# Per-head weights and norm factor copied to channels by transfers, layer norms in halves

**Profile.** How to read it: one execution, slowest core, us unless ns; L and a number is a source line. 1 busy time by engine, 2 the same in 40 slices (tenths; PEclk the granted TensorE clock), 3 DMA queues, 4 the chain that set the end, 5 groups by cost and what they waited for, 6 DMA issues and landing times.

```text
span 906.3 us, 11662 instructions
## 1 busy us (share of the span) xinstructions
PE 837.9 (92%) x4104; PEld 501.5 (55%) x4104; DVE 750.0 (83%) x1257; ACT 489.7 (54%) x787; POOL 99.2 (11%) x196
## 2 busy tenths in 40 slices
PE   6887757999999999999999999899999999998896
PEld 3344434664756466555655475555655576656444
DVE  6998998899998998899989997799989994464132
ACT  4975763975378524846396635856387535201400
POOL 2020011000210022001210122001200021001001
PEclk9998788999999999999999999999999999999898
DMA  9370142053403360243305530135304440220040
GB/s 330 127 140 1 47 93 47 24 131 79 94 1 82 96 117 12 74 110 71 70 1 144 135 71 1 38 88 111 68 24 105 82 94 0 55 62 13 0 105 23
DMA packets 36894, 67.17 MB, mean 74 GB/s; under 512 B 3811, under 2 KB 19430, under 8 KB 36838
## 3 DMA queue, kind: packets, MB, share of 16 engines
q1 hardware_dynamic: 29782, 40.88, 16.6%
q0 software_dynamic: 6912, 25.17, 14.7%
q10 hardware_dynamic: 144, 0.39, 0.1%
HBM read 20.29 MB, written 4.19 MB: 27 GB/s over the span
## 4 chain that ended last, share of the span: by engine, by line
PE 48%; DVE 25%; ACT 10%; issue 9%; DMA 6%; POOL 2%; SPq 0%; ACTq 0%; DVEq 0%; POOLq 0%
PE ps L868 7%; PE ps L877 7%; PE ps L893 6%; PE ps L751 5%; DVE sc L2516 4%; PE ps L833 4%; DMA acc<-sq 4%; PE ps L667 4%; PE ps L684 3%; DVE sc L2508 2%; PE ps L735 2%; PE ps L546 2%; DVE zc L2437 2%; ACT x L1665 2%; PE ps L810 1%
## 5 line engine op out<-in xcount | busy, mean ns | idle before, releaser
L2516 DVE TENSOR_TENSOR_SCAN sc<-mask,sc 128x1024 f32<-128x1024 bf16 x64 | 145.0, 2278 | 0.3
L877 PE MATMUL ps<-x2t,mv 128*128 128x512 f32 x256 | 118.7, 598 | 0.7 <-DVE wb L2739 0.7
L868 PE MATMUL ps<-cum,mw 128*128 128x512 f32 x256 | 118.2, 597 | 0.0
L893 PE MATMUL ps<-up,prod 128*128 128x256 f32 x512 | 115.6, 382 | 0.3
L893 PEld LDWEIGHTS ps<-up,prod 128*128 128x128 f32 x512 | 95.8, 190 | 18.2 <-issue 4.9
L2264 POOL DMA_DIRECT2D acc<-sq x48 | 42.4, 931 | 511.2 <-ACT sq L1574 511.1
L1574 ACT ACTIVATE sq<-sc 128x1024 f32<-128x1024 f32 x48 | 50.2, 1054 | 60.9 <-DVE sc L2516 48.4
L2508 DVE TENSOR_TENSOR sc<-sc,g 128x1024 f32<-128x1024 f32 x64 | 76.7, 1212 | 4.5 <-ACT sc L1558 4.3
L877 PEld LDWEIGHTS ps<-x2t,mv 128*128 128x128 f32 x256 | 47.0, 190 | 56.1 <-issue 48.2
L868 PEld LDWEIGHTS ps<-cum,mw 128*128 128x128 f32 x256 | 46.9, 190 | 56.1 <-issue 48.9
L2437 DVE SCALAR_TENSOR_TENSOR zc<-ps,cst,zc 128x510 f32<-128x510 f32 (+2 forms) x96 | 71.0, 744 | 7.7 <-ACT zc L1485 5.2
(11 more groups left out here) (235 smaller groups left out, 1348.6 us busy)
## 6 DMA issues: line engine op xcount, KB each, us to landing
acc<-sq POOLq DMA_DIRECT2D x48, 512.0 KB, 4.9
wb<-wT SPq DMA_DIRECT2D x64, 256.0 KB, 3.9
xt<-in_x_t_dram SPq DMA_DIRECT2D x8, 512.0 KB, 5.3
xs_a<-in_x_dram SPq DMA_DIRECT2D x8, 512.0 KB, 5.6
cin<-in_ctx_dram SPq DMA_DIRECT2D x8, 512.0 KB, 4.6
out_dram<-prod SPq DMA_DIRECT2D x16, 256.0 KB, 4.1
win<-in_in_proj_dram SPq DMA_DIRECT2D x1, 544.0 KB, 6.0
prod<-in_L_ffn_V_fwd_dram SPq DMA_DIRECT2D x1, 512.0 KB, 5.6
```

Of the source, the lines that this page charges most:

```text
L868: last = mm(o, mw[:, t, br, c:c + P], cum[:, t, :], start=(t == 0), stop=(t == 1))
L877: last = mm(o, mv[:, t, br, c:c + P], x2t[:, t, :], start=(t == 0), stop=(t == 1))
L893: return mm(o, prod[:, j, q * P:(q + 1) * P], up[:, j, :], start=(j == 0 and q % 2 == 0), stop=stop)
L2516: V.tensor_tensor_scan(flat, mask[:, 0:2 * T], flat, 0.0, ALU.mult, ALU.add)\
```

**Timings so far.**

| | before |
|---|---|
| median of 3 runs | 907.18 us |
| profiled execution: time, span | 908.16 us, 906.3 us |
| mean granted TensorE clock | 0.969 |
| TensorE matmul busy | 837.9 us (92%), 4104 matmuls |
| VectorE busy | 750.0 us (83%), 1257 instructions |
| ScalarE busy | 489.7 us (54%), 787 instructions |
| GpSimd busy | 99.2 us (11%), 196 instructions |
| transfers | 67.17 MB, 36894 packets |
| chain that ended last | PE 48%, DVE 25%, ACT 10%, issue 9%, DMA 6%, POOL 2% |

**Reference program.**

```python
z = conv(x @ in_proj_w) + conv_b
x_val, x_gate = z[..., :D].reshape(b, l, K, H), silu(z[..., D:2 * D])
s_raw = z[..., -K:].reshape(b, l, K, 1)                      # one score per head
p = exp(clip(score_scale * s_raw, -20.0, 20.0))
x5 = x_val[..., None]
phi = x5 * theta
poly = w[0] + w[1] * x5 - w[2] * square(x5)
p_w = (p * time_weight)[..., None]                           # the weight, one per head
num_re, num_im, den = cumsum(p_w * poly * cos(phi)), cumsum(p_w * poly * sin(phi)), cumsum(p_w)
inv_den = 1.0 / maximum(den, 1e-4)
re, im = num_re * inv_den, num_im * inv_den
mean_sq = (sum(square(re), -1) + sum(square(im), -1)) / (2.0 * H * M)
rs = rsqrt(mean_sq[..., None] + 1e-05)                       # the factor, one per head
y = re * rs * norm_scale[:H * M] @ W_re + im * rs * norm_scale[H * M:] @ W_im
x = layernorm(x + y * x_gate @ out_proj_w)
x = layernorm(x + autocorrelation_attention(x, ctx))
x = layernorm(x + experts(x))
```

**Change tried.** The matmuls, splits and the matrix `spreads` with its load are removed. The SyncE queue gets transfers within SBUF that copy each head's row of 256 tokens to its eight channels: six a chunk for the weight (into a new tile `per`), four a chunk for the factor (into `frac`, once its last use by the angles is over). The layer norms of all three stages work in halves of a chunk (two groups of 128 tokens): the addition of epsilon and the negation of the mean move from GpSimd to VectorE, and GpSimd computes power and shift for each half. The order of the steps is new on all engines and on the queue; the listings are left out here, except for the start of the queue's.

```diff
             @staged
-            def a_spread(i, h):
-                o = free_a(i, "pe", h)
-                if is_first(i) and h == 0:
-                    pe.wait_ge(act_s, 4)
-                pe.wait_ge(*VEC_A.at(i, "plow"))
-                pe.wait_ge(*ACT_A.at(i, "phigh"))
-                spread_heads(o, psel[:, :, H:H + P] if h else pouter).then_inc(*PE_A.tick("pe", h))
-            def a_factor(i, h):
-                o = free_a(i, "fe", h)
-                pe.wait_ge(*VEC_A.at(i, "flow"))
-                pe.wait_ge(*ACT_A.at(i, "fhigh"))
-                spread_heads(o, psel[:, :, h * P:(h + 1) * P]).then_inc(*PE_A.tick("fe", h))
...
+            def per_channel(dst, src, first, b):
+                heads = src[b * HEADS + first:b * HEADS + first + dst.shape[0] // HD, :]
+                return sp.dma_start(dst[:, b * L:(b + 1) * L], heads.unsqueeze(1).broadcast_to([heads.shape[0], HD, L]))
+            def spread_scores(i, h):
+                if not is_first(i):
+                    sp.wait_ge(*VEC_A.at(i - 1, "g", h))
+                sp.wait_ge(*ACT_A.at(i, "exp"))
+                for k, quarter_ in halves(h):
+                    if h and k:
+                        continue
+                    rows_ = slice(0, P) if h else slice(k * H, (k + 1) * H)
+                    for b in range(SEQ):
+                        per_channel(per[rows_, h, :], zs, quarter_ * H // HD, b).then_inc(spread_p[h], 16)
+            def spread_factor(i, h):
+                sp.wait_ge(*ACT_A.at(i, "f"))
+                sp.wait_ge(*ACT_A.at(i, "cos", UNITS - 1))
+                for b in range(SEQ):
+                    per_channel(frac[:, h, :], den, h * P // HD, b).then_inc(spread_f[h], 16)
...
+            load_weights("u")
+            load_weights("turn")
+            load_weights("out")
+            load_weights("v")
+            spread_scores(0, 0)
+            spread_scores(0, 1)
+            load_x(1)
+            load_weights("w")
+            load_weights("x")
+            load_weights("rest")
             load_weights("r")
-            load_weights("turn")
-            load_x(1)
...
     # ScalarE: scores, factor, layer norm
                     act.wait_ge(*VEC_A.at(i - 1, "den"))
-                    act.wait_ge(*VEC_A.at(i - 1, "plow"))
+                    for h in range(2):
+                        act.wait_ge(*all_p(i - 1, h))
...
                 A(zs[:, :], zs[:, :], ACT.Exp).then_inc(*ACT_A.tick("exp"))
-                A(pair[0:NS, :], zs[:, :], ACT.Copy).then_inc(*ACT_A.tick("phigh"))
...
                 A(den[:, :], den[:, :], ACT.Exp, scale=-0.5).then_inc(*ACT_A.tick("f"))
-                A(pair[0:NS, :], den[:, :], ACT.Copy).then_inc(*ACT_A.tick("fhigh"))
...
-            def ln_apply(i, k, xs, dst, OWN, POOL):
-                act.wait_ge(*POOL.at(i, "rstd", 3))
-                for q in range(NQ):
-                    A(dst[:, q, :], xs[:, q, :], ACT.Identity, bias=rs[k][:, 2, q:q + 1], scale=rs[k][:, 1, q:q + 1])\
+            def ln_apply(i, k, n, xs, dst, OWN, POOL):
+                act.wait_ge(*POOL.at(i, "shift", n))
+                for q in range(2 * n, 2 * n + 2):
+                    A(dst[:, q, :], xs[:, q, :], ACT.Identity, bias=rs[k][:, 1, q:q + 1], scale=rs[k][:, 0, q:q + 1])\
...
     # GpSimd
+            def rstd(i, k, n, VEC, OWN):
+                q = slice(2 * n, 2 * n + 2)
+                pool.wait_ge(*VEC.at(i, "eps", n))
+                G.tensor_tensor(rs[k][:, 0, q], rs[k][:, 2, q], half_[:, q], ALU.pow).then_inc(*OWN.tick("rstd", n))
+                pool.wait_ge(*OWN.at(i, "rstd", n))
+                pool.wait_ge(*VEC.at(i, "neg", n))
+                G.tensor_tensor(rs[k][:, 1, q], rs[k][:, 3, q], rs[k][:, 0, q], ALU.mult).then_inc(*OWN.tick("shift", n))
...
     # VectorE
-            def a_split(i):
-                TT(pair[NS:2 * NS, :], zs[:, :], pair[0:NS, :].bitcast(F32), ALU.subtract)\
-            def a_factor(i):
-                TT(pair[NS:2 * NS, :], den[:, :], pair[0:NS, :].bitcast(F32), ALU.subtract)\
...
-                dve.wait_ge(*PE_A.at(i, "pe", h))
-                STT(g[:, h, :], g[:, h, :], dw[:, 0:1], ps[:, BANK_A[("pe", h)], :], ALU.add, ALU.mult)\
+                dve.wait_ge(*all_p(i, h))
+                STT(g[:, h, :], g[:, h, :], dw[:, 0:1], per[:, h, :], ALU.add, ALU.mult)\
...
-                dve.wait_ge(*PE_A.at(i, "fe", h))
+                dve.wait_ge(*all_f(i, h))
                 dve.wait_ge(*ACT_A.at(i, "silu", h))
-                TT(zc[:, 2 + h, :], zc[:, 2 + h, :], ps[:, BANK_A[("fe", h)], :], ALU.mult)\
+                TT(zc[:, 2 + h, :], zc[:, 2 + h, :], frac[:, h, :], ALU.mult)\
...
+            def layer_norm(i, k, n, xs, VEC):
                 dve.wait_ge(*VEC.at(i, "res", n))
+                q = slice(2 * n, 2 * n + 2)
+                for r in range(2 * n, 2 * n + 2):
+                    V.bn_stats(st[k][:, r, :], xs[:, r, :]).then_inc(*VEC.tick("stats", r))
+                dve.wait_ge(*VEC.at(i, "stats", 2 * n + 1))
+                V.tensor_copy(seen[:, k:k + 1], st[k][:, 2 * n, 0:1])
+                for r in range(2 * n, 2 * n + 2):
+                    V.bn_aggr(mvr[k][:, r, :], st[k][:, r, :]).then_inc(*VEC.tick("aggr", r))
+                dve.wait_ge(*VEC.at(i, "aggr", 2 * n + 1))
+                TS(rs[k][:, 2, q], mvr[k][:, q, 1], EPS, None, ALU.add).then_inc(*VEC.tick("eps", n))
+                TS(rs[k][:, 3, q], mvr[k][:, q, 0], -1.0, None, ALU.mult).then_inc(*VEC.tick("neg", n))
```

More of the change, by code:

```diff
@@ L118 @@
 ACT_B = Steps("act_b", each("xf cf", range(2)) + ["ot"] + SPEC + ["exp", "wt"] + NORM)
-POOL_B = Steps("pool_b", each("rstd", range(4)))
+POOL_B = Steps("pool_b", each("rstd shift", range(2)))
 VEC_B = Steps("vec_b", each("fold", range(4)) + each("ot", range(2)) + each("pr", range(3)) + ["heads", "ca", "cb0", "cb1", "cb2", "corr", "top", "negmax",
@@ L128 @@
 ACT_C = Steps("act_c", each("xT", range(2)) + each("h", range(4)) + ["logit", "exp", "wT"] + NORM)
-POOL_C = Steps("pool_c", each("rstd", range(8)))
+POOL_C = Steps("pool_c", each("rstd shift", range(2)))
 VEC_C = Steps("vec_c", ["cum", "max", "sub", "sum", "inv", "weight", "copies"]
               + each("cw prod", range(NJ)) + LAYER_NORM)
-BANK_A = {("zs",): 2, ("z", 0): 1, ("out", 0): 0, ("out", 1): 0, ("z", 1): 0, ("pe", 0): 2, ("pe", 1): 2,
-          ("z", 2): 1, ("z", 3): 0, ("Y", 0): 2, ("Y", 1): 0, ("S",): 1, ("fe", 0): 1, ("fe", 1): 1}
+BANK_A = {("zs",): 2, ("z", 0): 1, ("out", 0): 0, ("out", 1): 0, ("z", 1): 0,
+          ("z", 2): 1, ("z", 3): 0, ("Y", 0): 2, ("Y", 1): 0, ("S",): 1}
 H = P // 2
@@ L227, in decoder_kernel @@
         scale = column("scale")
-        spreads = sb("spreads", [P, SEQ, D + P], F32R)
-        psel, pouter = spreads[:, :, 0:D], spreads[:, :, D:D + P]
+        per = sb("per", [P, 2, T])
         win = sb("win", [P, DT, NZ * P + HEADS])
@@ L299, in decoder_kernel @@
         mvr = [sb(f"mvr{n}", [P, NQ, 2]) for n in "abc"]
-        rs = [sb(f"rs{n}", [P, 3, NQ]) for n in "abc"]
-        minus = sb("minus", [P, NQ])
+        rs = [sb(f"rs{n}", [P, 4, NQ]) for n in "abc"]
         fq = spec[:, 0, :].rearrange("p (t n) -> p t n", t=DT)
@@ L328, in decoder_kernel @@
         w_small, w_attn = (sem(n) for n in ("w_small", "w_attn"))
-        w_spread, act_s, chain = (sem(n) for n in ("w_spread", "act_s", "chain"))
+        act_s, chain = (sem(n) for n in ("act_s", "chain"))
+        spread_p = [sem(f"spread_p{h}") for h in range(2)]
+        spread_f = [sem(f"spread_f{h}") for h in range(2)]
         added = [sem(f"pool_a_add{h}") for h in range(2)]
@@ L419, in _ @@
+            spread_factor(0, 0)
+            spread_factor(0, 1)
+            load_ctx(1)
             load_residual(0)
[L420 to L426, removed]
+            spread_scores(1, 0)
             load_x(2)
+            spread_scores(1, 1)
+            spread_factor(1, 0)
+            spread_factor(1, 1)
             load_residual(1)
-            load_ctx(1)
+            spread_scores(2, 0)
@@ L442, in _ @@
+            spread_factor(2, 1)
+            store(0, 0)
+            store(0, 1)
+            spread_scores(3, 1)
+            spread_scores(3, 0)
+            load_x(5)
             spread(1, 0)
-            spread(1, 3)
             spread(1, 1)
             load_residual(3)
+            spread(1, 2)
+            load_x(4)
+            load_ctx(3)
             spread(1, 4)
-            spread(1, 2)
             spread(1, 6)
+            spread(1, 3)
+            spread(1, 7)
             spread(1, 5)
-            store(0, 0)
@@ L465, in _ @@
+            spread(2, 2)
+            load_residual(4)
+            spread(2, 6)
             spread(2, 7)
-            spread(2, 6)
+            spread_factor(4, 0)
+            spread_factor(4, 1)
+            spread_scores(5, 0)
+            load_ctx(5)
+            load_x(6)
+            spread_scores(5, 1)
             spread(3, 1)
             spread(3, 0)
-            spread(3, 4)
+            store(2, 0)
```

(140 more changed lines are left out.)

1396 lines of the change are left out of this document (651 added, 745 removed).

**Estimate beforehand.** The prediction took TensorE to bound the kernel from 160 to 760 us. It summed 907.2 - 13.3 (matmuls) - 2 (start) + 2 (copy latency) to about 894 us, range 882 to 906.

**Effect.** Run time went down by 1.6%.

The kernel after takes 892.26 us (median of four runs, 891.52 to 893.3) against 907.46 us for the kernel before on the same chip: ratio 0.9838, 95% interval 0.9824 to 0.9853, which is 15.2 us less.

A forecast was written before the change was run, and what follows sets the result against it.

The forecast's parts named there:

- Bound by TensorE, so its floor falls by what is taken off: From 160 to 760 us: TensorE, busy 588.6 of 600 us, binds; removing the matmuls lowers its floor to 575 us.
- The 13.3 us of matmuls: From 160 to 760 us: removing the 48 matmuls that copy score weights and norm factor saves 13.3 us of TensorE.
- Two microseconds in the start: In the start: 5.4 us of spreads go, but the span hangs on other work, so 2 us saved.
- a chain that TensorE mostly covers already: Layer norms: halves let ScalarE start before the second half is measured, shortening this chain; no gain in the sum.
- Ninety-six small operations at 7 to 8 us: VectorE, norms by halves: 96 tiny operations, each about half a 0.16 us aggregation, give back 7 to 8 us.
- The factor's path of "about 3.5 us now": ScalarE copy to first gate product: about 3.5 us before the change, 443.5 to 447.1 us in the chain.
- Two microseconds for the copies' latency: Factor copies within SBUF, near 3 us each: mostly hidden by other chunks' matmuls, charged 2 us in all.
- The rival that was named: TensorE's in-order queue: factor copies 3 to 4 us late lose 28 us, about 920 us; chance of slower 0.11.

**Why the prediction was right in its number and wrong in most of its terms.**

The forecast was 894 us, range 882 to 906; measured were 892.26 us. It summed 13.3 us of matmuls in the steady part, 2 us in the start, and 2 us paid for the latency of the copies. The total was right, its terms were not: the matmuls were worth less than was put down, the start nothing, and two things to which the sum gave no term, the norms by halves and the new order, were worth more. That they came out at the same total is in part luck.

**The main cause.** All of the 15.2 us are gained behind the first 160 us: at that point both kernels have the same work left but for 24 pairs of spreading matmuls. From there to the end TensorE is busy for 8.8 us less (718.8 to 710.0) and idle for 6.4 us less (27.5 to 21.1). The 8.8 us are in the main the spreading matmuls: left out alone, they lowered its busy time there by 8.4 us (718.8 to 710.4). But their removal by itself does not make the kernel faster by it. It needs the norms by halves and the new order, without which more than half of the time comes back as waits between TensorE and VectorE; with them the waits fall even below those of the kernel before. Against 907.5 us before:

- matmuls gone and nothing put in their place, old order and old norms: 903.06 us, 4.1 less than before;
- transfers in their place, old order and old norms: 927.2 us, 20 more;
- transfers and norms by halves in the old order: 921.5 us; with the new order 892.3, so the order is worth 29 us with the transfers in place, of which 3 us lie in the start;
- transfers and new order with whole norms: 908.7 us; with halves 892.3, so the halves are worth 16.5 us there, and 5.0 us in the old order with the matmuls kept.

The parts don't add, so no share of the 15.2 us can be given to one of them alone. Neither order was fitted to the combination it was tried with, so these figures hold for these two orders. The new order with halves and with the matmuls kept was not run; as added TensorE time came back in full in the kernel after (below), an estimate for it is 892.3 plus 11.0, about 903 us.

Both engines are over 90% busy in the steady part (TensorE 98 to 99%, VectorE 92 to 93%), and each works in a fixed order: a delay on the chain from factor through output projection and norm to the next transforms reaches TensorE unless other work stands in its order at that place.

Over the whole run TensorE is busy for 14.0 us less (837.9 to 823.9), and its idle time looks unchanged (68.4 and 67.2 us). That hides what happened: 5.2 of the 14.0 us lie in the start and bought nothing. A part of the 14.0 can be no work at all: the mean granted clock was 0.969 before and 0.973 after, and kernels with the same 4040 matmuls show 822.1 us at 0.975 and 835.0 at 0.960.

**"Bound by TensorE, so its floor falls by what is taken off": half right.** It holds for the kernel after: 26.5 us of added matmuls cost 26.4 us. It did not hold for the kernel before, where 11.0 us taken off gave 4.1. Adding and taking off are not the same test, and nothing was added to the kernel before. A queue that is busy 588.6 of 600 us is close to its bound, not alone on it; VectorE at 553.5 of 600 was the second, and the order ties the two together.

**The 13.3 us of matmuls: mis-sized.** Busy times of pipelined matmuls overlap with those of their neighbours. A pair was shown as 0.51 us and held the queue for 0.35 us from start to next start. 24 pairs in the steady part are 8.4 us, not 13.3; 32 in all are 11.2 us, where the run without them measured 11.0.

**Two microseconds in the start: failed.** TensorE was busy for 5.2 us less there and idle for 5.2 us more, and the first chunk ended no sooner; its squares are summed at 66 us in both kernels.

**Norms by halves shorten "a chain that TensorE mostly covers already", and so stood in the sum at nothing: failed.** They are worth 5.0 us alone and 16.5 us in the new order. From second residual to applied norm took 5.9 us over the whole chunk and 4.2 us by halves, 1.7 us for one norm of one chunk: 1.0 of it on ScalarE, which applies the norm to half as much, and 0.7 on GpSimd, two of whose four operations moved to VectorE. Two such norms a chunk, a and b, would be 27 us over eight chunks, an estimate from this one. In the old order most of that is covered, as the words say, but 5.0 us came out; in the new one more than half of it did.

**Ninety-six small operations at 7 to 8 us: mis-sized, and without harm.** Between whole norms and halves in the new order VectorE's busy time differs by 12.6 us (741.6 to 754.2), and by 12.8 us in the old (750.0 to 762.8), 16 small copies among it. The price of one, half of an aggregation, was near: they are recorded as 0.16 to 0.17 us each, as an aggregation is, but start 0.07 to 0.08 us apart. What the estimate left out is the waiting for the aggregation's result: two aggregations held VectorE for 0.27 us before the first of the small operations started, where four of them let an operation that doesn't need their result start after 0.29 us. That is about 0.12 us in each half, beside 0.15 us for the pair. The Trainium skill, in "VectorE: DVE Perf Modes", section "The TRN2 errata — SBUF-src ops pay a fixed extra latency per instruction", gives (N + 151) cycles at 0.96 GHz for a float32 tensor_tensor, measured at N = 512 and 2048; carried to N = 2 that is an estimate of 159 ns from the page. The traces here show 160 to 170 ns as the recorded time of tensor_scalar operations of that size.

**The factor's path of "about 3.5 us now": misread.** It was taken from the copy of the factor on ScalarE, at 443.5 us, to a row at 447.1 us that lies behind the first gate product. That product starts at 446.35 us, 2.9 us after the factor is ready. In the kernel after the same path takes 5.9 us, so at this chunk it became 3 us longer, and other work of VectorE covered that. The factor copies were expected near 3 us and land 3.7 us after issue (median), as long as the copies of the expert weights, which are twice their size.

**Two microseconds for the copies' latency: right for the new order, and for that alone.** There they cost 0.2 us (892.26 against 892.11 with weight and factor for free). In the old order they cost 24 us (927.2 against 903.1), about 6 of them in the start, where the first chunk's squares were summed at 72 us and not at 65. The factor copies land 3.7 us after issue in the kernel after (median), 3.9 in the old order; what differs is whether VectorE and TensorE have other work. Moving only the gate products and the output projections later did not win it back (926.6 us): VectorE's wait for the factor fell from 24.4 to 5.1 us, and its waits for TensorE at the residuals of stages b and a rose from 3.3 and 8.2 to 15.6 and 14.0 us. The Trainium skill says in "DMA: Bandwidth & Descriptors", section "Rules for kernel authors", to issue a transfer early and wait on its semaphore late. This case agrees with it where the whole order is written so; where only the wait was moved, work that TensorE needed moved with it and nothing was gained.

**The rival that was named** (each factor copy 3 to 4 us late, 28 us lost, about 920 us) is close to what happened in the old order: 921.5 us with both other parts, 927.2 without the halves, and there VectorE's waits for the factor were 24.4 us over the eight chunks. What kept it away is the new order, to which the sum gave no term at all, though it is worth 29 us with the transfers in place.

**What to carry to other kernels.**

Take the price of a matmul, or of any small operation, from start to next start in the timeline, not from its busy row. Ask which engine comes second: here it was busy for 553 of 600 us against 589 for the first, and in the old order only 4.1 of 11.0 us freed on the first came back. Look at each stretch by itself: idle time summed over the run hid 5.2 us more in the start and 6.4 us less behind it. A change that trades work for latency has to be timed together with its own order of steps: here the same transfers were 20 us too slow in the old order and cost nothing in the new one. A short chain that is repeated in each chunk, such as a norm's last few small operations, was worth splitting here although it added about 12 us of work to the second busiest engine.

**What the runs showed of the hardware.**

- A float32 matmul of 128x256 with its own weights held TensorE for 0.41 us a call and is recorded as two instructions (64 calls, 128 records, 26.5 us); the float32r ones are recorded as one and held it for 0.17 us each (64 calls, 11.0 us).
- 8 MB more of copies within SBUF, in 1 KB rows, did not slow the other transfers: the copies of the expert weights landed in 3.7 us (3.9 before), and the kernel with the copies taken out was no faster.
- A matmul of eight columns still held the queue for 0.13 us, against about 0.17 us for each of the two of 256 columns that it replaced.
- VectorE's operations on two elements a partition are recorded as 0.16 to 0.17 us and start 0.07 to 0.08 us apart.
- The same 4040 matmuls are shown as 822.1 us of TensorE busy time at a mean granted clock of 0.975 (new order, weight and factor for free) and as 835.0 us at 0.960 (transfers in the old order), with the other kernels between them. A few microseconds of busy time between two kernels need not be work.
